# Windowed attention and depthwise convolution on eight cores: softmax weights kept in fp32 up to the broadcast matmul, in place of two fp16 parts

## The chip, the cores and the metric

The kernel runs on the 8 NeuronCores of one Trainium2 chip. The batch of 32 images is divided, 4 images to a core, and the cores exchange nothing. The time is the device time of the slowest core in microseconds (us).

## The reference, cut to what matters

```python
# x: (32, 56, 56, 96); 12 heads of 8 channels; 3x3 windows at stride 2, padding 1
xn = groupnorm(x)
v = xn @ W_v
x_pool = xn.reshape(b, 28, 2, 28, 2, c).mean(axis=(2, 4))
a = (x_pool @ W_a + b_a).reshape(b, 28*28, 12, 9, 9)
a = softmax(a * scale, axis=-1)                  # 9 rows of 9 weights for each window and head
out = einsum('bnpqk,bnpkd->bnpqd', a, v_patches) # 9x9 weights times the window's 9 values
y = fold(out)                                    # overlapping windows are added up
x = x + (y @ W_o + b_o)
x = x + depthwise_conv3x3(groupnorm(x), sign(w))
```

## The kernel before, in words

Channels lie on partitions. A core computes its four images as three and a third: image 0 is "shared", its 12 heads are split into three groups of 4 ("riders"), and each group rides along with images 1, 2 and 3, so that 96 channels and 32 rider channels fill 128 lanes. The riders' softmax weights go to DRAM (`part_stash`) and are read back into the spare rows of `stack`. Each image is worked on in two halves of 14 window rows (`h` = 0, 1).

For one half the steps are, by their names in the tables: `log` (TensorE matmul, 9 of them) and `logr` (its eviction with bias into `att`, weights k innermost), `max`, `sub`, `exp`, `sum`, `inv` (softmax, in thirds and ninths of the rows), then `up` (L989, ScalarE: the reciprocal times 4096), `mul` (L590: the probabilities, in place in `att`), `high` (L621 or L623: a copy to fp16, `parts[0]`) and `low` (L599: the remainder, to fp16, `parts[1]`). `stash` (L748) or `stack` (L734, L739) are the DMAs that move both parts on: `stack` puts them under each other on partitions, 36 rows of each part for three head groups of window rows, a copy shifted by one column, and the riders' rows (`xstack`, L772).

The fold and the einsum are done together. There are 64 terms in a half, two to a slot, 32 slots (`g` runs to 63 over both halves of an image). `bcast` (L1227) multiplies `stack` by a 0/1 selection matrix `sel` so that each of the 128 lanes gets its head's weight for 392 pixels; because both fp16 parts are among the 128 contracted rows, one fp16 matmul adds them up. Eight terms of a half need two matmuls, as their window rows are spread over two pieces of `stack`: 432 matmuls for 384 terms. `product` (L1105, VectorE) multiplies the slot's two broadcast terms with the values in `VAL`; `pre` (L886, GpSimd) adds the two products of 125 of the 192 slots; `add` (L1244, TensorE, fp32) multiplies by `W_o` and sums in PSUM bank `acc`. Only two `bc` buffers exist, so `bcast` of slot g waits for `product` of slot g-2; products have four buffers.

```python
after(pe, ("product", *neighbour(i, g, -2)))
for a in range(2):
    _, _, _, who = TERMS[2 * s + a]
    for n, ((si, qi, ki), (sj, qj, kj), which) in enumerate(who):
        last = nc.tensor.matmul(
            banks(i, g)[0:LANES, a, 0:UNIT], sel[:, which, :],
            stack[h][:, qi, ki * TAPS + kj, si:si + HALF, sj:sj + WIN],
            start=(n == 0), stop=(n == len(who) - 1))
```

The order on each of the five queues is written out by hand in five tables (`SYNC`, `TENSOR`, `SCALAR`, `VECTOR`, `GPSIMD`), a step per entry; `after` makes a step wait on semaphores for its inputs and buffers. Work on the next half's softmax is interleaved with the products of this half. After the last product come the rest of the convolution (taps on VectorE, GpSimd and, at L1264, TensorE) and the stores.

Of the kernel before, what the change touches and what calls it, by code (L numbers as in the profile page):

```python
# [10 lines left out]
WIN = SIDE // 2  # L11
# [48 lines left out]
PARTS = 2  # L60
VARIANTS = TAPS + 1
MAIN = PARTS * VARIANTS * HEADS
STACKED = MAIN + PARTS * VARIANTS * RIDERS
SELS = TAPS + 1
PART_UP = 4096.0
# [33 lines left out]
log:0.0.5 in:1.4 log:0.0.6 in:1.5 in:1.2 log:0.0.8 in:1.6 log:0.0.7 in:1.1 ga0:1 gb0:1 V:0.0.0-1 log:1.0.0-8  # L99
V:0.0.2-3 log:0.1.0-4 V:1.0.0-3 log:0.1.5-6 V:0.1.0-3 log:0.1.7-8 in:2.3 in:2.6 log:1.1.0-4 V:1.1.0-1 bcast:1.0-1  # L100
V:1.1.2-3 log:1.1.5-6 bcast:1.2 log:1.1.7 bcast:1.3 add:1.0 bcast:1.4 add:1.1 bcast:1.5 add:1.2 bcast:1.6 add:1.3
bcast:1.7 add:1.4 bcast:1.8 add:1.5 log:1.1.8 add:1.6 bcast:1.9 add:1.7 bcast:1.10 add:1.8 bcast:1.11 add:1.9
bcast:1.12 add:1.10 bcast:1.13 add:1.11 bcast:1.14 add:1.12 bcast:1.15 in:2.1 bcast:1.16 addb:1.12 bcast:1.17
add:1.13 in:2.0 add:1.14 bcast:1.18 add:1.15 bcast:1.19 add:1.16 in:2.2 add:1.17 bcast:1.20 add:1.18 bcast:1.21
add:1.19 bcast:1.22 in:2.5 in:2.4 bcast:1.23 add:1.20 bcast:1.24 add:1.21 ga0:2 bcast:1.25 add:1.22 bcast:1.26
add:1.23 bcast:1.27 add:1.24 bcast:1.28 add:1.25 bcast:1.29 add:1.26 gb0:2 bcast:1.30 add:1.27 addb:1.27 add:1.28
bcast:1.31 add:1.29 log:2.0.0-1 add:1.30 log:2.0.2 add:1.31 log:2.0.3-8 V:2.0.0-3 log:2.1.0-2 bcast:1.32 log:2.1.3
bcast:1.33 log:2.1.4 bcast:1.34 log:2.1.5 add:1.32 log:2.1.6 bcast:1.35 log:2.1.7 add:1.33 bcast:1.36 log:2.1.8
bcast:1.37 add:1.34 bcast:1.38 add:1.35 bcast:1.39 add:1.36 bcast:1.40 add:1.37 in:3.6 add:1.38 bcast:1.41 in:3.0
bcast:1.42 in:3.3 add:1.39 bcast:1.43 add:1.40 bcast:1.44 add:1.41 bcast:1.45 add:1.42 bcast:1.46 add:1.43  # L110
# [12 lines left out]
add:2.36 bcast:2.39 add:2.37 bcast:2.40 out:1.3 log:3.1.1 add:2.38 bcast:2.41 log:3.1.2 add:2.39 bcast:2.42 add:2.40
bcast:2.43 add:2.41 bcast:2.44 log:3.1.3 add:2.42 bcast:2.45 log:3.1.4-5 add:2.43 bcast:2.46 add:2.44 log:3.1.6
bcast:2.47 log:3.1.7 addb:2.44 bcast:2.48 add:2.45 bcast:2.49 add:2.46 bcast:2.50 add:2.47 bcast:2.51 add:2.48
bcast:2.52 add:2.49 bcast:2.53 add:2.50 bcast:2.54 add:2.51 bcast:2.55 out:1.4 bcast:2.56 add:2.52 out:1.5 add:2.53
bcast:2.57 add:2.54 bcast:2.58 add:2.55 log:3.1.8 add:2.56 bcast:2.59 add:2.57 bcast:2.60 add:2.58 bcast:2.61
add:2.59 bcast:2.62 out:1.6 bcast:2.63 addb:2.59 add:2.60 bcast:3.0 add:2.61-62 bcast:3.1 in:4.6 bcast:3.2 add:2.63
in:4.1 in:4.5 V:3.1.0 add:3.0 V:3.1.1 add:3.1 bcast:3.3 add:3.2 bcast:3.4 ga1:2 V:3.1.2-3 in:4.2 bcast:3.5-6 add:3.3
gb1:2 bcast:3.7 add:3.4 in:4.3 add:3.5 bcast:3.8 in:4.0 bcast:3.9 add:3.6 bcast:3.10 add:3.7 bcast:3.11 add:3.8  # L130
bcast:3.12 add:3.9 bcast:3.13 add:3.10 bcast:3.14 add:3.11 bcast:3.15 add:3.12 bcast:3.16 in:4.4 bcast:3.17
addb:3.12 add:3.13-14 bcast:3.18 add:3.15 bcast:3.19 add:3.16 bcast:3.20 add:3.17 bcast:3.21 add:3.18 bcast:3.22
add:3.19 bcast:3.23 ow:4.0 bcast:3.24 add:3.20 bcast:3.25 add:3.21-22 bcast:3.26 add:3.23 bcast:3.27 add:3.24
bcast:3.28 add:3.25 ow:4.1 add:3.26 bcast:3.29 add:3.27 bcast:3.30-31 addb:3.27 add:3.28 bcast:3.32 add:3.29
bcast:3.33 add:3.30 bcast:3.34 add:3.31 bcast:3.35 ow:4.2 out:2.0 bcast:3.36 add:3.32-33 bcast:3.37 add:3.34
bcast:3.38 add:3.35 bcast:3.39 add:3.36 bcast:3.40 add:3.37 bcast:3.41 add:3.38 bcast:3.42 add:3.39 bcast:3.43
add:3.40 bcast:3.44 add:3.41 bcast:3.45 add:3.42 bcast:3.46 add:3.43 bcast:3.47 add:3.44 bcast:3.48 ow:4.3 addb:3.44
bcast:3.49 add:3.45 out:2.1 add:3.46 bcast:3.50 add:3.47 bcast:3.51 add:3.48 bcast:3.52 add:3.49 bcast:3.53 add:3.50
bcast:3.54 add:3.51 bcast:3.55 ow:4.4 bcast:3.56 add:3.52 out:2.2 add:3.53 bcast:3.57 add:3.54 bcast:3.58 add:3.55
bcast:3.59 add:3.56 bcast:3.60 add:3.57 bcast:3.61 add:3.58 bcast:3.62 add:3.59 bcast:3.63 ow:4.5 addb:3.59 add:3.60  # L140
out:2.3 add:3.61 ow:4.6 add:3.62 out:2.4 add:3.63 warm:3.0-4 ga1:3 warm:3.5-6 ow:4.7 out:2.5 warm:3.7-12 gb1:3
warm:3.13 out:2.6 warm:3.14-16 ga1:4 warm:3.17-20 conv:3.1.0 conv:3.0.0 conv:3.1.1 gb1:4 conv:3.0.1 conv:3.1.2
conv:3.0.2 conv:4.3.0 out:3.0 conv:4.3.1 out:3.1 conv:4.3.2 out:3.2 warm:3.21-22 out:3.3 warm:3.23-29 out:3.4
warm:3.30-33 out:3.5-6 out:4.0-6
# [4 lines left out]
sq0:1.0-1 exp:0.0.0-1 gb0r:1 normed:0.0 exp:0.0.2 up:0.0.0 pnorm:1.0 Vr:0.0.1 logr:1.0.0 up:0.0.1 high:0.0.0  # L149
logr:1.0.2-3 up:0.0.2 high:0.0.1 logr:1.0.5 high:0.0.2 logr:1.0.7-8 pnorm:0.1 Vr:0.0.2-3 normed:1.0 logr:0.1.0-1  # L150
exp:1.0.0-1 logr:0.1.3 exp:1.0.2 logr:0.1.4 Vr:1.0.0-2 up:1.0.0 Vr:1.0.3 normed:0.1 up:1.0.1-2 logr:0.1.5-6 Vr:0.1.0
high:1.0.2 high:1.0.1 startx:1 logr:0.1.8 pnorm:1.1 inr:2.3 inr:2.6 logr:1.1.0-2 exp:0.1.0 exp:0.1.2 exp:0.1.1
# [115 lines left out]
def build_program(nc, x, W_v, W_a, b_a, W_o, b_o, w_conv, ident, group, select, out, part_stash, value_stash,  # L268
# [4 lines left out]
    with ctx:  # L273
# [389 lines left out]
        def first_part(eng, engine, step):  # L663
            _, i, h, n = step
            if i < 2:

                eng.wait_ge(pads_zero, N_PADS)

# [684 lines left out]
```

## Time and profile before

| | us |
|---|---|
| median of 3 runs | 559.07 (558.99 to 561.13) |
| the profiled execution, slowest core | 560.3 (its span; no other time of it is given) |
| the eight cores' spans in it | 554.7 to 560.3 |
| TensorE busy | 449.5 (80%) |
| VectorE busy | 477.8 (85%) |
| ScalarE busy | 352.1 (63%) |
| GpSimd busy | 397.6 (71%) |

Busy time is the union of the instructions' spans on an engine. On TensorE a matmul's span reaches beyond the point at which the next one may begin, so a busy PE is not a full PE; the start-to-start times in a timeline tell what a matmul occupies. An fp32 matmul of the program stands in the trace as two MATMUL records, an fp16 matmul as one. The loop of this text is the stretch from the first `bcast` (114.2 us) to the last `add` (its record ends at 501.5 us); the head lies before it, the tail behind it.

### The profile page before, as it was taken

How to read it: one execution, taken by the hardware profiler on the slowest of the kernel's cores; microseconds unless marked ns; L12 is line 12 of the kernel's file. 1: busy time of each engine (PE TensorE's matmuls, PEld its weight loads, DVE VectorE, ACT ScalarE, POOL GpSimd, SP SyncE). 2: the span in 40 equal slices, each digit the busy share in tenths (PEclk: the TensorE clock that was granted, in tenths of full speed). 3: DMA queues.
4: the chain of work that ended last, by engine and by line, in shares of the span. 5: the costliest groups of instructions: out<-in, count | busy, mean ns of one | idle time of the engine just before them, and what ended most of it. 6: DMA issues, size and time to landing. Idle time of an engine off the chain costs nothing.

```text
span 560.3 us, 5958 instructions; the slowest of 8 cores (554.7 to 560.3 us)
## 1 busy us (share of the span) xinstructions
PE 449.5 (80%) x1616; PEld 236.9 (42%) x1616; DVE 477.8 (85%) x549; ACT 352.1 (63%) x483; POOL 397.6 (71%) x397
## 2 busy tenths in 40 slices
PE   5855496888856778896978998888977999989972
PEld 3632131334423324452434554444443555556461
DVE  4029999979838866999988999999999999997996
ACT  5597878724472875555687767763696443258774
POOL 5016757557909744879687899897878899981884
PEclk9886856579995877999998999999999999999985
DMA  6320251700453350115222222004412500110022
GB/s 145 79 85 0 74 141 40 181 25 0 78 98 50 70 120 5 37 40 141 39 39 64 69 53 53 13 5 105 105 33 63 128 7 15 32 32 26 13 84 78
DMA packets 24537, 34.52 MB, mean 62 GB/s; under 512 B 3624, under 2 KB 23024, under 8 KB 24368
## 3 DMA queue, kind: packets, MB, share of 16 engines
q1 hardware_dynamic: 24504, 34.14, 26.3%
q8 instruction: 13, 0.21, 0.2%
q14 instruction: 20, 0.16, 0.1%
HBM read 12.54 MB, written 10.29 MB: 41 GB/s over the span
## 4 chain that ended last, share of the span: by engine, by line
PE 32%; DVE 15%; POOL 13%; issue 11%; DMA 6%; ACT 4%; SPq 2%; DVEq 0%; ACTq 0%; POOLq 0%
PE acc L1244 14%; PE bc L1227 7%; DVE prod L1105 6%; POOL prod L886 5%; DMA part_stash<-part 4%; PE bc L1264 4%; PE side L1203 4%; POOL att L590 3%; POOL part L599 3%; DMA stack<-part 2%; DVE strip L1134 2%; ACT part L621 2%; POOL att L583 2%; DVE acc L1134 2%; PE side L1185 1%
## 5 line engine op out<-in xcount | busy, mean ns | idle before, releaser
L1244 PE MATMUL acc<-prod,wo 128*128 128x392 f32 x518 | 209.6, 507 | 14.4 <-POOL prod L886 8.0
L1105 DVE TENSOR_TENSOR prod<-bc,VAL 128x784 f32<-128x784 f32 x192 | 180.1, 961 | 11.7 <-PE bc L1227 10.0
L886 POOL TENSOR_TENSOR prod<-prod 128x392 f32<-128x392 f32 x125 | 130.8, 1058 | 25.4 <-DVE prod L1105 24.8
L1227 PE MATMUL bc<-stack,sel 128*128 128x392 f16 x432 | 108.8, 344 | 34.7 <-DVE prod L1105 27.4
L1244 PEld LDWEIGHTS acc<-prod,wo 128*128 128x128 f32 x518 | 93.8, 193 | 64.2 <-POOL prod L886 18.2
L893 POOL TENSOR_TENSOR X<-X,signed 96x448 f32<-96x448 f32 x80 | 92.7, 1161 | 13.8 <-ACT X L1014 7.7
L1227 PEld LDWEIGHTS bc<-stack,sel 128*128 128x128 f16 x432 | 39.7, 100 | 113.6 <-DVE prod L1105 49.3
L599 POOL TENSOR_TENSOR part<-att,part 108x504 f16<-108x504 f32 (+1 forms) x36 | 57.9, 1617 | 30.8 <-ACT part L621 17.1
L1022 ACT ACTIVATE signed<-XP,taps 96x448 f32<-96x448 f32 x72 | 47.2, 662 | 39.5 <-POOL X L893 39.0
L1203 PE MATMUL side<-pooled,wa 96*108 96x392 f32 (+1 forms) x108 | 57.3, 645 | 13.2 <-ACT VAL L621 6.1
L621 ACT ACTIVATE part<-att 108x1260 f16<-108x1260 f32 (+1 forms) x21 | 50.8, 2431 | 20.9 <-DVE att L590 13.6
L612 ACT ACTIVATE att<-side,ba 108x392 f32<-108x392 f32 (+1 forms) x50 | 47.0, 978 | 22.3 <-PE side L1203 21.8
L1080 DVE TENSOR_REDUCE top<-att 108x140 f32<-108x1260 f32 (+1 forms) x24 | 33.3, 1410 | 30.5 <-ACT att L612 30.5
L590 POOL TENSOR_TENSOR att<-att,top 108x504 f32<-108x504 f32 (+1 forms) x39 | 39.8, 1034 | 25.0 <-ACT top L989 24.9
L599 DVE TENSOR_TENSOR part<-att,part 108x252 f16<-108x252 f32 (+1 forms) x36 | 43.6, 1235 | 14.6 <-DMA part_stash<-part 9.2
L583 POOL TENSOR_TENSOR att<-att,top 108x504 f32<-108x504 f32 (+1 forms) x43 | 44.5, 1051 | 9.4 <-DVE top L1080 9.4
L1211 PE MATMUL side<-XN,wv 96*96 96x392 f32 (+1 forms) x64 | 37.3, 708 | 11.2 <-ACT XN L612 4.5
L1134 DVE SCALAR_TENSOR_TENSOR strip<-XP,taps,strip 96x448 f32<-96x448 f32 x63 | 42.7, 678 | 1.5 <-ACT strip L1007 1.2
L984 ACT ACTIVATE att<-att 108x1260 f32<-108x1260 f32 (+1 forms) x24 | 28.6, 1216 | 17.3 <-POOL att L583 9.8
L590 DVE TENSOR_TENSOR att<-att,top 108x504 f32<-108x504 f32 (+1 forms) x33 | 35.3, 1095 | 4.2 <-ACT top L989 4.1
L1203 PEld LDWEIGHTS side<-pooled,wa 96*108 96x108 f32 x108 | 21.0, 214 | 39.1 <-ACT att L612 15.8
L1086 DVE TENSOR_REDUCE top<-att 108x140 f32<-108x1260 f32 (+1 forms) x24 | 33.3, 1400 | 0.5 <-ACT att L984 0.5
(113 smaller groups left out, 582.2 us busy)
## 6 DMA issues: line engine op xcount, KB each, us to landing
tok_in<-in_x SPq DMA_DIRECT2D x35, 168.0 KB, 3.5
stack<-part SPq DMA_DIRECT2D x18, 275.3 KB
out<-tok_out SPq DMA_DIRECT2D x28, 168.0 KB, 2.1
stack<-part SPq DMA_DIRECT2D x18, 256.9 KB
part_stash<-part SPq DMA_DIRECT2D x6, 275.3 KB
stack<-part_stash SPq DMA_DIRECT2D x18, 91.8 KB
part_stash<-part SPq DMA_DIRECT2D x6, 256.9 KB
stack<-part_stash SPq DMA_DIRECT2D x18, 85.6 KB
```

The source lines that it names most:

```text
L583: ins.tensor_tensor(att[b][:, c, :], att[b][:, c, :], over_taps(top[b][:, c]), ALU.subtract).then_inc(done(engine, step), 1)
L590: ins.tensor_tensor(att[b][:, c, :], att[b][:, c, :], over_taps(top[b][:, c]), ALU.mult).then_inc(done(engine, step), 1)
L599: ins.tensor_tensor(low, a4(i, h)[:, :, r], high, ALU.subtract).then_inc(done(engine, step), 1)
L621: ins = nc.scalar.activation(to, source, ACT.Identity)
L886: nc.gpsimd.tensor_tensor(p[:, 0, :], p[:, 0, :], p[:, 1, :], ALU.add).then_inc(done("gpsimd", ("pre",)), 1)
L893: nc.gpsimd.tensor_tensor(y, y, signed[:, pool_taps.index((i, part, n)) % 2, :, :], ALU.add).then_inc(done("gpsimd", ("ptap",)), 1)
L1022: nc.scalar.activation(signed[:, m % 2, :, :], around(i, part, t), ACT.Identity, scale=sg[:, t:t + 1]).then_inc(done("scalar", ("signed",) ...
L1105: nc.vector.tensor_tensor(prod[:, slot_no(i, g) % PRODUCTS, :, :].rearrange("c a (i j) -> c a i j", j=WIN), b, v, ALU.mult).then_inc(done( ...
L1134: nc.vector.scalar_tensor_tensor(home(i)[:, rows_of_strip(part), :] if last else y, around(i, part, t), sg[:, t:t + 1], y, ALU.mult, ALU.a ...
L1203: nc.tensor.matmul(bank[0:QN, 0:ROWS[h] * WIN], wa[:, k, :, :], pooled[:, 0:ROWS[h], :], start=True, stop=True).then_inc(done("tensor", (" ...
L1227: last = nc.tensor.matmul(banks(i, g)[0:LANES, a, 0:UNIT], sel[:, which, :], stack[h][:, qi, ki * TAPS + kj, si:si + HALF, sj:sj + WIN], s ...
L1244: last = nc.tensor.matmul(acc[0:LANES, 0:UNIT], wo[:, :], prod[:, slot_no(i, g) % PRODUCTS, a, :], start=first, stop=s == LAST[c] and a == ...
```

## The change

The softmax weights stay in fp32. `mul` now reads `att` and writes the one buffer `part` (k outermost) directly; `up`, `high` and `low` are gone from all tables. `stack` is fp32, and its 128 rows are two groups of 64: the 27 pieces (three window-row groups times nine weights) are placed in 14 slots of group A and 13 of group B (`PLACE`, `RUNS`, `SHIFTED`), in such a way that two pieces that one term adds up share a slot. So each of the 384 terms is one fp32 matmul, with one of twelve selection matrices. `TENSOR` is unchanged; the other tables lose the removed steps, and in `SYNC` the two halves of each `stack`, `stash` and `xstack` become one step.

```diff
-PARTS = 2
 VARIANTS = TAPS + 1
-MAIN = PARTS * VARIANTS * HEADS
+GROUP_ROWS = 64
+SLOTS_A, SLOTS_B = 14, 13
+PLACE = {(0, k): (0, k) for k in range(KK)}
+PLACE |= {(1, k): (0, KK + k) if k < 5 else (1, KK + k - 5) for k in range(KK)}
+PLACE |= {(2, k): (1, k - 6) if k >= 6 else (1, 3 + k) for k in range(KK)}
+RUNS = [(0, 0, 9, 0, 0), (1, 0, 5, 0, 9), (1, 5, 4, 1, 9), (2, 6, 3, 1, 0), (2, 0, 6, 1, 3)]
+SHIFTED = [(0, 0, 3, 0, 2), (1, 0, 1, 0, 11), (1, 3, 2, 1, 9), (2, 6, 1, 1, 2), (2, 0, 2, 1, 5)]
...
-        sel = sb("sel", [STACKED, SELS, LANES], F16)
+        sel = sb("sel", [2 * GROUP_ROWS, 3 * VARIANTS, LANES])
...
-        parts = [sb(f"part{p}", [QN, KK, ROWS[0], GRID], F16) for p in range(PARTS)]
-        stack_n = TAPS * KK * (HALF + 1) * GRID
-        stack_flat = [sb(f"stack{h}", [STACKED, stack_n + stack_n % 2], F16) for h in range(2)]
+        part = sb("part", [QN, KK, ROWS[0], GRID])
+        stack = [sb(f"stack{h}", [2 * GROUP_ROWS, SLOTS_A, HALF, GRID]) for h in range(2)]
...
         def times_inverse(eng, ins, engine, step):
             _, i, h, k = step
-            after(eng, ("up", i, h, k // THIRDS))
-            c, b = columns_of(h, k), buffer(i, h)
-            ins.tensor_tensor(att[b][:, c, :], att[b][:, c, :], over_taps(top[b][:, c]),
+            after(eng, ("inv", i, h, k // THIRDS), moved(*half_before(i, h)))
+            r = rows_of(h, k)
+            t = top[buffer(i, h)][:, columns_of(h, k)].rearrange("r (i j) -> r i j", j=WIN)
+            ins.tensor_tensor(part[:, :, r, 0:WIN], a4(i, h)[:, :, r],
+                              bass.AP(t.tensor, t.offset, [t.ap[0], [0, KK], *t.ap[1:]]),
                               ALU.mult).then_inc(done(engine, step), 1)
-
-        def second_part(eng, ins, engine, step):
-            _, i, h, k = step
-            after(eng, ("high", i, h, k // THIRDS), moved(*half_before(i, h), 1))
-            r = rows_of(h, k)
-            low, high = (parts[p][:, :, r, 0:WIN] for p in (1, 0))
-            ins.tensor_tensor(low, a4(i, h)[:, :, r], high, ALU.subtract).then_inc(done(engine, step), 1)
...
-            def restack(i, h, p):
+            def restack(i, h):
...
-                after(sp, *(each("low", i, h, n=NINTHS) if p else each("high", i, h, n=THIRDS)),
-                      ("bcast", own_before(i), (h + 1) * SLOTS - 1))
-                for q in range(TAPS):
-                    sp.dma_start(stack[h][p * PN:(p + 1) * PN, q, :, 0:ROWS[h], :],
-                                 parts[p][q * PN:(q + 1) * PN, :, 0:ROWS[h], :]).then_inc(stacked[h][p], DMAS)
...
+                after(sp, *each("mul", i, h, n=NINTHS), ("bcast", own_before(i), (h + 1) * SLOTS - 1))
+                for qi, k, n, g, s in RUNS:
+                    r0, nr = piece_rows(h, qi)
+                    sp.dma_start(stack[h][g * GROUP_ROWS:g * GROUP_ROWS + PN, s:s + n, 0:nr, :],
+                                 part[qi * PN:(qi + 1) * PN, k:k + n, r0:r0 + nr, :]).then_inc(stacked[h], DMAS)
...
-            def scaled_up(i, h, n):
-                after(act, ("inv", i, h, n))
-                t = top[buffer(i, h)][:, columns_of(h, n, THIRDS)]
-                nc.scalar.activation(t, t, ACT.Identity, scale=PART_UP).then_inc(done("scalar", ("up",)), 1)
...
                 after(pe, ("product", *neighbour(i, g, -2)))
                 for a in range(2):
                     _, _, _, who = TERMS[2 * s + a]
-                    for n, ((si, qi, ki), (sj, qj, kj), which) in enumerate(who):
-                        last = nc.tensor.matmul(
-                            banks(i, g)[0:LANES, a, 0:UNIT], sel[:, which, :],
-                            stack[h][:, qi, ki * TAPS + kj, si:si + HALF, sj:sj + WIN],
-                            start=(n == 0), stop=(n == len(who) - 1))
+                    _, (sj, _, _), which = who[0]
+                    group, slot = PLACE[who[0][0][1], who[0][0][2] * TAPS + who[0][1][2]]
+                    heads = sel[:, (2 if len(who) == 2 else group) * VARIANTS + which, :]
+                    last = nc.tensor.matmul(banks(i, g)[0:LANES, a, 0:UNIT], heads, stack[h][:, slot, :, sj:sj + WIN],
+                                            start=True, stop=True)
```

The queue of SyncE, which issues all DMAs, around the stash of the shared image's second half (`stash:0.1`, the rows `part_stash<-part`). Before:

```order
L778 DMA VAL<-value_stash 32x1829
L748 DMA part_stash<-part 36x9x406 x3
L786 DMA sum_stash<-XN 32x392
L724 DMA tok_in<-in_x 112x384
L772 DMA stack<-part_stash 4x27x406 x3
L772 DMA stack<-part_stash 4x9x405
L724 DMA tok_in<-in_x 112x384
L748 DMA part_stash<-part 36x9x406 x3
```

In the change:

```order
L770 DMA VAL<-value_stash 32x1829
L778 DMA sum_stash<-XN 32x392
L703 DMA tok_in<-in_x 112x384 x2
L728 DMA part_stash<-part 36x9x377
L728 DMA part_stash<-part 36x5x406
L728 DMA part_stash<-part 36x4x406
L728 DMA part_stash<-part 36x3x406
L728 DMA part_stash<-part 36x6x406
L735 DMA part_stash<-part 12x3x376
```

The first part's stash stood ahead of a store of riders' sums (`xstore:1.0.0`) and of a load; now the whole stash stands behind that store and two loads.

VectorE at the boundary between the two halves of image 1: from slot 31's `product` (the row `prod<-bc,VAL`) to the next half's `max` (TENSOR_REDUCE). Before:

```order
L1105 TENSOR_TENSOR prod<-bc,VAL 128x784
L1092 RECIPROCAL top<-top 108x140
L1092 RECIPROCAL top<-top 108x112
L590 TENSOR_TENSOR att<-att,top 108x504
L590 TENSOR_TENSOR att<-att,top 108x252
L590 TENSOR_TENSOR att<-att,top 108x504
L590 TENSOR_TENSOR att<-att,top 108x252
L1115 TENSOR_TENSOR X_1<-acc,X_1 96x14x28
L623 CAST part<-att 108x9x4x28
L599 TENSOR_TENSOR part<-att,part 108x9x2x28 x2
L599 TENSOR_TENSOR part<-att,part 108x9x28 x2
L1080 TENSOR_REDUCE top<-att 108x140 x2
```

In the change:

```order
L1091 TENSOR_TENSOR prod<-bc,VAL 128x784
L1078 RECIPROCAL top<-top 108x140
L1078 RECIPROCAL top<-top 108x112
L587 TENSOR_TENSOR part<-att,top 108x9x2x28
L587 TENSOR_TENSOR part<-att,top 108x9x28
L587 TENSOR_TENSOR part<-att,top 108x9x2x28
L587 TENSOR_TENSOR part<-att,top 108x9x28
L1101 TENSOR_TENSOR X_1<-acc,X_1 96x14x28
L1066 TENSOR_REDUCE top<-att 108x140 x2
```

The cast and the four subtractions are gone; the four multiplications write `part` themselves.

## Rows read from the trace of the kernel before

**Rows 1.** The page: TensorE's granted clock in 40 slices of 14 us.
```profile
PEclk9886856579995877999998999999999999999985
```

**Rows 2.** Six half-images, tail: length; busy PE, PEld, DVE, ACT, POOL; clock; DMA.
```profile
114.20:212.30 98.10, 74.20 (x232) 35.20 (x233) 72.75 (x75) 52.47 (x65) 62.27 (x57) 0.85 0.34 61
212.30:273.60 61.30, 52.86 (x201) 27.46 (x202) 57.73 (x59) 34.94 (x47) 47.56 (x45) 0.96 0.20 54
273.60:333.70 60.10, 53.42 (x200) 28.80 (x199) 54.56 (x66) 44.69 (x62) 49.90 (x51) 0.97 0.26 55
333.70:398.40 64.70, 56.47 (x209) 29.49 (x210) 63.77 (x65) 37.39 (x48) 55.19 (x53) 1.00 0.23 54
398.40:455.10 56.70, 49.25 (x197) 25.39 (x196) 55.72 (x66) 39.16 (x50) 49.19 (x51) 1.00 0.31 67
455.10:501.50 46.40, 46.06 (x189) 26.29 (x188) 46.05 (x63) 17.87 (x29) 45.86 (x45) 1.00 0.07 20
501.50:560.30 58.80, 43.01 (x196) 28.64 (x194) 49.64 (x78) 41.81 (x72) 32.28 (x37) 0.84 0.17 51
```

**Rows 3.** Groups by line and form: count, busy us, mean ns, idle before.
```profile
L1244 PE MATMUL acc<-prod,wo 128*128 128x392 f32 x518 | 209.6, 507 | 14.4 <-POOL prod L886 8.0 <-DVE X L1115 3.7 <-ACT XN L1001 1.8
L1105 DVE TENSOR_TENSOR prod<-bc,VAL 128x784 f32<-128x784 f32 x192 | 180.1, 961 | 11.7 <-PE bc L1227 10.0 <-PE acc L1244 1.1
...
L1227 PE MATMUL bc<-stack,sel 128*128 128x392 f16 x432 | 108.8, 344 | 34.7 <-DVE prod L1105 27.4 <-issue 7.0
```

**Rows 4.** Timeline of TensorE in a dense stretch of the loop: start, us, what.
```profile
318.20 0.51 PE L1227 MATMUL bc<-stack,sel 128*128 128x392 f16 x2
318.55 1.48 PE L1244 MATMUL acc<-prod,wo 128*128 128x392 f32 x4
319.86 0.51 PE L1227 MATMUL bc<-stack,sel 128*128 128x392 f16 x2
```

**Rows 5.** Busy us in the loop of logits (L1203), values (L1211) and input transposes (L1177).
```profile
114.20:501.50 387.30, 37.36 (x80) 14.36 (x80) 0.95 0.25 54
...
114.20:501.50 387.30, 18.20 (x36) 6.49 (x36) 0.95 0.25 54
...
114.20:501.50 387.30, 10.10 (x76) 8.34 (x76) 0.95 0.25 54
```

**Rows 6.** Timeline of the DMA queue and of GpSimd around the second stash.
```profile
154.13 3.29 SPq L748 DMA_DIRECT2D part_stash<-part  x3
...
168.06 1.94 SPq L772 DMA_DIRECT2D stack<-part_stash  x3
...
168.13 3.11 POOL L599 TENSOR_TENSOR part<-att,part 108x504 f16<-108x504 f32 x2 [13.78 <-DMA part_stash<-part]
```

**Rows 7.** Timeline of the DMA queue at the boundary of image 1's halves, and VectorE's next product.
```profile
192.09 0.85 SPq L734 DMA_DIRECT2D stack<-part  x1
...
206.46 0.78 SPq L739 DMA_DIRECT2D stack<-part  x1
...
213.33 0.97 DVE L1105 TENSOR_TENSOR prod<-bc,VAL 128x784 f32<-128x784 f32 x1 [3.48 <-PE bc L1227]
```

**Rows 8.** Busy us of the removed `low` (L599: VectorE, GpSimd), head and loop.
```profile
0.00:114.20 114.20, 13.36 (x12) 11.90 (x6) 0.72 0.36 93
114.20:212.30 98.10, 4.49 (x6) 18.02 (x12) 0.85 0.34 61
212.30:501.50 289.20, 25.71 (x18) 27.94 (x18) 0.99 0.22 51
```

**Rows 9.** Timeline of the head: `sel`'s load, first logits, last stack DMA, first broadcast.
```profile
6.31 0.42 SPq L806 DMA_DIRECT2D sel<-select  x1
...
22.81 3.11 PE L1203 MATMUL bc<-pooled,wa 96*108 96x420 f32 x4 [2.79 <-ACT pooled L612]
...
110.45 0.80 SPq L739 DMA_DIRECT2D stack<-part  x1
...
114.19 1.46 PE L1227 MATMUL bc<-stack,sel 128*128 128x392 f16 x4 [3.22 <-issue]
```

More of the change, by code:

```diff
@@ L644, in logits @@
                 eng.wait_ge(weights_in, DMAS * N_W)
-            after(eng, *each("low", *half_before(i, h, 2), n=NINTHS))
+            after(eng, *each("mul", *half_before(i, h, 2), n=NINTHS))
             bank = bank_of(eng, "log", i, h, k)
@@ L661, in values @@
                    bank[0:CH, 0:(r1 - r0) * SIDE].rearrange("c (r w) -> c r w", w=SIDE))
[L663 to L667, printed above, removed]
-            after(eng, *(("mul", i, h, k) for k in ninths_of(n)), moved(*half_before(i, h), 0))
-            r = rows_of(h, n, THIRDS)
-            copied(engine, step, parts[0][:, :, r, 0:WIN], a4(i, h)[:, :, r])
         scratch = [step for step in programs["scalar"] if step[0] in ("sq0", "sq1", "sum1")]
@@ L745, in stash @@
-            def stash(i, h, p):
-                after(sp, *(each("low", i, h, n=NINTHS) if p else each("high", i, h, n=THIRDS)))
-                for q in range(TAPS):
-                    sp.dma_start(part_stash[h, p][:, q, :, 0:ROWS[h], :],
-                                 parts[p][q * PN:(q + 1) * PN, :, 0:ROWS[h], :]).then_inc(stashed[h][p], DMAS)
+                after(sp, *each("mul", i, h, n=NINTHS), ("bcast", own_before(i), (h + 1) * SLOTS - 1))
[3 more added lines that the diff above has]
+                                 part[qi * PN:(qi + 1) * PN, k:k + n, r0:r0 + nr, :]).then_inc(stacked[h], DMAS)
@@ new lines, in restack @@
+                for qi, k, n, g, s in SHIFTED:
+                    r0, nr = piece_rows(h, qi)
+                    row, m = g * GROUP_ROWS + PN, nr * GRID - 1
+                    to = stack[h][row:row + HEADS, s:s + TAPS * n - 2:TAPS]
+                    of = part[qi * PN:qi * PN + HEADS, k:k + TAPS * n - 2:TAPS]
+                    sp.dma_start(to.rearrange("r s i j -> r s (i j)")[:, :, 0:m],
+                                 of.rearrange("r s i j -> r s (i j)")[:, :, r0 * GRID + 1:r0 * GRID + 1 + m],
+                                 ).then_inc(stacked[h], DMAS)
@@ L780, in store_riders @@
             def store_riders(i, h, c):
-                after(sp, ("xout", i, h, c), *(each("low", i, 1, n=NINTHS) if i == TAIL - 1 else ()))
+                after(sp, ("xout", i, h, c), *(each("mul", i, 1, n=NINTHS) if i == TAIL - 1 else ()))
                 rows = slice(RIDERS * DIM * (i - 1), RIDERS * DIM * i)
@@ L828, in _ @@
             nc.gpsimd.memset(eps[:, :], 1e-5).then_inc(pads_zero, 1)
-            for p in range(PARTS):
-                nc.gpsimd.memset(parts[p][:, :, :, WIN:GRID], 0.0).then_inc(pads_zero, 1)
+            nc.gpsimd.memset(part[:, :, :, WIN:GRID], 0.0).then_inc(pads_zero, 1)
             for h in range(2):
@@ L905, in rim_of_tail @@
             def rim_of_tail(i, _):
-                after(pool, *each("low", TAIL - 1, 0, n=NINTHS))
+                after(pool, *each("mul", TAIL - 1, 0, n=NINTHS))
                 then(nc.gpsimd.memset(tail_p[:, 0:PAD_P:PAD_P - 1, :], 0.0))
@@ L1216, in broadcast @@
                 if s == 0:
-                    after(pe, *each("stack", i, h, n=PARTS), *each("xstack", i, h, n=PARTS))
+                    after(pe, ("stack", i, h), ("xstack", i, h))
                     if i == 1:
```

395 lines of the change are left out of this document (195 added, 200 removed).

## The prediction

> **What bounds the kernel now.** I read the page's slices of the granted clock first, then the busy times by stage, then the groups by line, and last the timeline where a wait or a spacing decides. The six half-images of the loop take 98.1, 61.3, 60.1, 64.7, 56.7 and 46.4 us, 387.3 in all [rows 2]. From 333.7 us on VectorE is busy 165.5 of 167.8 us: it and TensorE share the bound there, and in the last half-image TensorE's records cover 46.06 of 46.4 us, GpSimd's 45.86, VectorE's 46.05. The first half-image is no such stretch: TensorE 74.2 of 98.1 us.
>
> How full TensorE really is, the spacing of its records tells. In a dense stretch a slot's pair of fp16 broadcasts starts at 318.20, the next matmul at 318.55: the pair occupies 0.35 us though its records cover 0.51. Four fp32 records, that is two matmuls of the same 392 columns, run from 318.55 to 319.86: 1.31 us [rows 4]. All eight weight and data passes of both kinds are inside those numbers. So in the loop TensorE does 192 x 0.35 + 48 x 0.17 = 75 us of broadcasts (432 matmuls, 48 over the pairs), 518 x 0.328 = 170 us of `add` [rows 3], and the rest: logits, values and input transposes are busy 37.4 + 18.2 + 10.1 us [rows 5], less 0.16 us of overhang for each of their 77 steps 53 us, with some 7 us (an estimate) for output transposes and the eight matmuls of the tail image 60. That is 305 us of work in 387, so 82 us are idle. The granted clock is at one of two levels, 1.2 or 2.4 GHz; the loop is at the upper one but for parts of the first three half-images (means 0.85, 0.96, 0.97) [rows 1, 2].
>
> **The change part by part.** *The broadcast.* 384 fp32 matmuls in place of 432 fp16 ones. No row shows a broadcast in fp32, but `add` is the same form: 128 rows by 128 columns, 392 moving columns, weights loaded anew for each record. I take its 1.31 us a pair. Against 0.35 that is +0.96 x 192 = 184 us, less the 48 matmuls that merging saves, 48 x 0.17 = 8: **+176 us of TensorE work**, 29.4 in each half-image. The ends: fp16's price (then -8 us) and 1.31 plus the two weight loads uncovered; I take the row of equal form, and since 1.31 holds its loads already, I keep only +0.05 us a pair (10 us) above it. The Trainium skill (Perfetto Trace Analysis, Engine Utilization) gives fp32 in low and high parts half the output rate. Read as the price of a whole matmul, that would add some 50 us of work rather than 176; each fp32 record here does run at half the fp16 rate, but there are two of them to a matmul, so the row says four times, and the row decides.
>
> *What idle time absorbs.* TensorE's order is unchanged, so the work adds straight on wherever TensorE is full, and first eats the 82 us of idle time elsewhere. With the new broadcast a slot costs TensorE 481/192 = 2.5 us on average, and the `product` it waits for 0.96 us [rows 3]. A bcast needs the product two slots back, so even VectorE's blocks of 4 us between products are mostly covered. What stays idle, by place:
> - First half-image, half clock. The head ends at the lower level and the first 5 us of the loop stay there, and some of the gap at its end: 5 us.
> - First half-image, the one buffer `part`. `mul` of (1,1) must wait until all of `stash:0.1` has landed, and the order puts that stash behind two loads that wait for TensorE's transposes at slot 17. Today the second part's stash is issued from 154.13 and has landed at 168.06; GpSimd waits 13.8 us for it [rows 6]. In the change TensorE has about 42 us of work up to that place and reaches it some 47 us after the first broadcast; ten issues and landing cost 14 to 17 us (today three issues cost 13.9), while TensorE has five slots, 12 us, that need nothing from it. Stall 5.5 us, between 0 and 12. Behind the waiting `mul` stand `pre` of slot 20 and `product` of slot 21.
> - Boundary to (1,1)->`bcast` of slot 32. Today the stack DMAs begin at 192.09, the last issues at 206.46 and the product follows at 213.33: 21 us [rows 7], behind `high` and `low`. In the change one chain of product, two reciprocals and four multiplications (about 7 us), ten issues of 0.8 us and 3 to 5 of landing, 19 us, against 13 us of logits and values that TensorE has to do there: stall 7 us, between 3 and 14.
> - The other five half-images: a dense one today loses 2%, of 80 us 1.6; with the odd block of VectorE or a wait for logits I take 3.4 each: 17 us, between 5 and 35.
>
> Together 34.5 us stay of 82, so 47.5 are absorbed: **loop +176 - 47.5 = +128.5 us**. It then lasts 516 us, of which TensorE works 481.
>
> *Steps removed.* `low` was 43.6 us of VectorE and 57.9 us of GpSimd, of these 13.4 and 11.9 in the head [rows 8]; with `high` and `up` gone from ScalarE too. In the loop these engines no longer set the time, so this is worth nothing beyond what the boundary above holds. If TensorE were not the bound, it would be the gain. In the head it is on the path: VectorE's logits evictions, and by them TensorE's transposes and the SyncE queue, stand behind `low`. I expect 10 us off that, and lose about 5, since the stack of (1,0) is now one step behind both loads, with ten issues of 0.8 us and all its data landing after them, where today only three pairs remained; the last is issued at 110.45 and the first broadcast starts at 114.19 [rows 9]. **Head -5 us**, between -12 and +3.
>
> *`mul`* now reads with a stride and writes `part`, as `low` did. By the totals `low` took GpSimd 57.9 us in 36 and VectorE 43.6 in 36 [rows 8], 1.6 and 1.2 us each, of which a plain `mul` costs most already; at most 0.5 us more in 39 GpSimd steps. TensorE covers it: 0. Without that cover it would be 20 us of GpSimd. It also waits for the half before to be stacked; but for (1,1), priced above, that lands many slots ahead.
>
> *DMAs.* `stack` has 10 issues in place of 12, `stash` 10 for 6, `xstack` 9 or 13 for 8. The queue is never late for a broadcast but at the two places above; in 2.5 us a slot it has more room than today. The larger `sel` (786 KB for 128) is issued at 6.31 and needed at 22.81 [rows 9]; even at the 67 GB/s of the busiest half-image [rows 2] its extra 0.66 MB takes 10 us: 0. Tail: the same steps after the last product, 58.8 us [rows 2]: 0.
>
> **Sum**, against the profiled execution's 560.3 us (the only time given of it, 1.2 above the median of the runs shown): 560.3 + 128.5 - 5 = 683.8, and for a median some 1 less: **683 us**.
>
> **The rivals.**
> 1. *More stalls* (0.13). All of a half's weights must be stacked before its first broadcast and `part` is free only then. If at each of the six boundaries that chain is late by some 6 us, the loop is 552 us: **720**. For it: 21 us at one boundary today [rows 7]; against: the later steps stand 8 and more slots, 20 us, ahead of their use.
> 2. *The granted clock falls* (0.04). Eight cores with TensorE full of fp32 work may draw more than is granted. Rows: the last half-image is 99% covered at a mean of 1.00, on the lines of `add` for the most part [rows 2, 4], which speaks against. At the mean of the first half-image today, 0.85 [rows 2], 481 us of work would be 85 more: **769**. The Trainium skill (TensorE: Matmul & The Clock Gate, Part 1) tells of a limiter that gives a die 13 of 16 clock pulses when three of its cores run dense matmuls; by that the time would be some 795. No row of this trace shows such a level.
> 3. *The other side: cheap broadcasts* (0.04). If a 0/1 selection in fp32 streamed at fp16's pace, TensorE would have 8 us less to do, and VectorE, full from 333.7 us, would be rid of 25.7 us of `low` after 212.3 us [rows 8], the boundary of some 9, the head of 5: 560 - 40 = **520**. It decides at a pair below 0.6 us. For it: the removed work is on the engine that is full today. Against: four records in 1.31 us [rows 4]; the data path does not know the values.
>
> **How the numbers follow.** The forecast (0.78) has its own range 662 to 712: the low end with 17 us of idle kept, and head -10; the high end with 10 us of uncovered loads, 15 more of stalls and head +0. The remaining 0.01 is for an unforeseen equal time. The range **660 to 722** takes in rival 1. Chances: faster by over 0.5% (about what a measurement of this kernel can tell from no change) 0.04, within it 0.01, slower 0.95.
>
> **What would show it.** Right: in the loop broadcast pairs start-to-next 1.31 us apart, 768 records of L1215; TensorE's records cover 95% and more of every half-image but the first; the half-images from the second on take 77 to 88 us; VectorE busy near 60% there, with waits for `bc`; granted clock 1.00 after the first boundary; first broadcast at 102 to 117 us; a wait of GpSimd for `part_stash` near slot 20. Wrong: pairs well under 1.31 us (rival 3), a mean clock below 0.95 after slot 32 (rival 2), or TensorE waiting for `stack` at several boundaries (rival 1).

## The result, and the profile after

The change takes 682.78 us (median of 4 runs, 682.55 to 683.22) against 559.03 (558.08 to 561.13) of the kernel before: 1.220 times as long, 95% interval 1.217 to 1.223. The forecast was 683. In some executions, of the kernel before and of two variants, the cores of one die show a lower mean granted clock and the time is longer (the worst on record is one of 752.7 us, with four cores at 0.82 to 0.83 and the other four at 0.93); the ratios leave such executions out, and none of them was profiled.

The stages of the profiled execution on its slowest core (length; busy time of PE, PEld, DVE, ACT, POOL, each with its count; granted clock; DMA share and GB/s). The first six are the half-images of the loop, cut at the same steps as [rows 2], the seventh is the tail:

```profile
111.00:224.10 113.10, 99.69 (x288) 53.23 (x288) 65.76 (x67) 41.52 (x55) 47.78 (x45) 0.91 0.23 53
224.10:304.00 79.90, 79.88 (x257) 46.15 (x258) 51.59 (x54) 26.95 (x40) 43.46 (x43) 0.97 0.16 40
304.00:384.40 80.40, 80.40 (x255) 46.29 (x254) 50.08 (x61) 38.67 (x58) 43.67 (x46) 1.00 0.17 41
384.40:468.00 83.60, 83.60 (x265) 48.20 (x264) 60.11 (x62) 29.63 (x41) 48.82 (x48) 1.00 0.17 42
468.00:545.70 77.70, 76.63 (x254) 43.91 (x253) 51.12 (x60) 31.86 (x46) 44.69 (x46) 1.00 0.20 46
545.70:621.30 75.60, 75.59 (x244) 43.95 (x243) 47.94 (x62) 16.81 (x28) 46.06 (x44) 1.00 0.04 12
621.30:681.30 60.00, 44.48 (x197) 29.72 (x195) 49.92 (x78) 41.81 (x72) 31.70 (x37) 0.82 0.17 50
```

The loop went from 387.3 to 510.3 us, +123.0; the head from 114.2 to 111.0; the tail from 58.8 to 60.0. From the second half-image on TensorE's records leave 1.1 us of 397.2 uncovered. VectorE, which was busy 165.5 of 167.8 us in the last three half-images of before [rows 2], is now busy 159.2 of 236.9, and what it waits for is above all the broadcast. The groups by line and form (count, busy us, mean ns, idle before and its releasers):

```profile
L1215 PE MATMUL bc<-stack,sel 128*128 128x392 f32 x768 | 290.8, 503 | 14.9 <-DMA stack<-part 11.1 <-DVE prod L1091 3.7
L1230 PE MATMUL acc<-prod,wo 128*128 128x392 f32 x518 | 202.6, 493 | 0.7 <-DVE X L1101 0.7
L1091 DVE TENSOR_TENSOR prod<-bc,VAL 128x784 f32<-128x784 f32 x192 | 186.1, 972 | 162.2 <-PE bc L1215 145.4 <-PE acc L1230 16.5
L1215 PEld LDWEIGHTS bc<-stack,sel 128*128 128x128 f32 x768 | 146.7, 194 | 122.1 <-DMA stack<-part 13.1 <-issue 6.8 <-DVE prod L1091 5.4
```

768 records for 384 terms, where [rows 3] had 432. VectorE's idle time ahead of `product` was 11.7 us and is 162.2. The spacing, from TensorE's timeline in the fourth half-image (start, us, what):

```profile
434.46 1.48 PE L1215 MATMUL bc<-stack,sel 128*128 128x392 f32 x4
435.77 1.48 PE L1230 MATMUL acc<-prod,wo 128*128 128x392 f32 x4
437.09 1.48 PE L1215 MATMUL bc<-stack,sel 128*128 128x392 f32 x4
```

A pair of fp32 broadcasts through the 0/1 matrix occupies 1.31 us from its start to the next, the same as two `add` matmuls with full weights. From 230 us to the end of the loop TensorE's mean granted clock is 1.00, the upper of its two levels (2.4 GHz); in the 5.9 us before that it is 0.55.

Where TensorE does stand still is the first half-image. Timelines of TensorE, the DMA queue, GpSimd and VectorE there, and of TensorE at the boundary to the second half-image:

```profile
167.40 0.93 PE L1163 MATMUL side<-idn,tok_in 112*96 112x112 f32 x8
171.88 2.98 PE L1215 MATMUL bc<-stack,sel 128*128 128x392 f32 x4 [3.55 <-DVE prod L1091]
```
```profile
156.81 6.61 SPq L728 DMA_DIRECT2D part_stash<-part  x5
163.46 4.88 SPq L735 DMA_DIRECT2D part_stash<-part  x5
...
205.05 8.24 SPq L713 DMA_DIRECT2D stack<-part  x5
213.33 5.62 SPq L720 DMA_DIRECT2D stack<-part  x5
```
```profile
169.92 3.15 POOL L587 TENSOR_TENSOR part<-att,top 108x504 f32<-108x504 f32 x2 [7.90 <-DMA part_stash<-part]
```
```profile
169.88 1.06 DVE L587 TENSOR_TENSOR part<-att,top 108x504 f32<-108x504 f32 x1 [5.26 <-DMA part_stash<-part]
170.86 0.96 DVE L1091 TENSOR_TENSOR prod<-bc,VAL 128x784 f32<-128x784 f32 x1
```
```profile
224.12 2.98 PE L1215 MATMUL bc<-stack,sel 128*128 128x392 f32 x4 [4.65 <-DMA stack<-part]
```

The first DMA of the stash is issued at 156.81, behind the two loads, the last ends at 168.34. `mul` waits for it until 169.92 on GpSimd and 169.88 on VectorE; slot 23's broadcast waits for the product at 170.86, which stands behind VectorE's `mul`. The broadcast's four records span 2.98 us, twice the usual 1.48: after its idle time TensorE was at 1.2 GHz. At the boundary the ten stack DMAs need 13.9 us to issue and the next broadcast starts at 224.12, 27.5 us after the last record of slot 31's (which ends at 195.14 + 1.48 = 196.62).

### The profile page after: what moved, and what is told of

It is laid out like the page before. It is cut to its first block, busy times and chain, and to the rows that moved or that the text cites. A ratio compares the mean times of both kernels' runs of the same rounds, so it can differ in the third digit from the quotient of the medians.

```text
span 681.3 us, 6482 instructions; the slowest of 8 cores (676.1 to 681.3 us)
## 1 busy us (share of the span) xinstructions
PE 610.5 (90%) x1952; PEld 346.2 (51%) x1952; DVE 444.7 (65%) x510; ACT 298.0 (44%) x438; POOL 353.4 (52%) x360
## 4 chain that ended last, share of the span: by engine, by line
PE 61%; DVE 4%; SPq 2%; issue 1%; DMA 1%; ACT 1%; DVEq 0%; ACTq 0%
PE bc L1215 31%; PE acc L1230 20%; PE bc L1250 3%; PE side L1189 2%; DVE strip L1120 1%; PE side L1197 1%; DVE acc L1120 1%; PE side L1171 1%; SPq L713 1%; PE bc L1268 1%; DMA stack<-part 1%; PE side L1258 1%; PE side L1163 1%; DVE part L587 1%; SPq L720 1%
## 5 line engine op out<-in xcount | busy, mean ns | idle before, releaser
L1215 PE MATMUL bc<-stack,sel 128*128 128x392 f32 x768 | 290.8, 503 | 14.9 <-DMA stack<-part 11.1
L1091 DVE TENSOR_TENSOR prod<-bc,VAL 128x784 f32<-128x784 f32 x192 | 186.1, 972 | 162.2 <-PE bc L1215 145.4
L1215 PEld LDWEIGHTS bc<-stack,sel 128*128 128x128 f32 x768 | 146.7, 194 | 122.1 <-DMA stack<-part 13.1
L1230 PE MATMUL acc<-prod,wo 128*128 128x392 f32 x518 | 202.6, 493 | 0.7 <-DVE X L1101 0.7
L884 POOL TENSOR_TENSOR X<-X,signed 96x448 f32<-96x448 f32 x80 | 92.0, 1152 | 17.5 <-ACT X L1000 7.7
L587 POOL TENSOR_TENSOR part<-att,top 108x504 f32<-108x504 f32 (+1 forms) x39 | 53.5, 1389 | 32.3 <-DVE top L1078 15.2
L1189 PE MATMUL side<-pooled,wa 96*108 96x392 f32 (+1 forms) x108 | 51.0, 583 | 9.1 <-ACT att L602 5.5
L987 ACT ACTIVATE XN<-acc 32x392 f32<-32x392 f32 x24 | 11.8, 490 | 102.4 <-PE acc L1230 102.1
L575 POOL TENSOR_TENSOR att<-att,top 108x504 f32<-108x504 f32 (+1 forms) x43 | 42.3, 1003 | 25.7 <-DVE top L1066 25.6
L587 DVE TENSOR_TENSOR part<-att,top 108x504 f32<-108x504 f32 (+1 forms) x33 | 37.8, 1172 | 5.4 <-DMA part_stash<-part 5.3
L926 ACT ACTIVATE X<-side 96x448 f32<-96x448 f32 x21 | 20.4, 995 | 28.1 <-PE side L1163 27.8
L1163 PE MATMUL side<-idn,tok_in 112*96 112x112 f32 x140 | 22.0, 293 | 8.6 <-DMA tok_in<-in_x 5.8
```

What stands on the lines that cost most here:

```text
L575: ins.tensor_tensor(att[b][:, c, :], att[b][:, c, :], over_taps(top[b][:, c]), ALU.subtract).then_inc(done(engine, step), 1)
L587: ins.tensor_tensor(part[:, :, r, 0:WIN], a4(i, h)[:, :, r], bass.AP(t.tensor, t.offset, [t.ap[0], [0, KK], *t.ap[1:]]), ALU.mult).then_in ...
L884: nc.gpsimd.tensor_tensor(y, y, signed[:, pool_taps.index((i, part, n)) % 2, :, :], ALU.add).then_inc(done("gpsimd", ("ptap",)), 1)
L1091: nc.vector.tensor_tensor(prod[:, slot_no(i, g) % PRODUCTS, :, :].rearrange("c a (i j) -> c a i j", j=WIN), b, v, ALU.mult).then_inc(done( ...
L1189: nc.tensor.matmul(bank[0:QN, 0:ROWS[h] * WIN], wa[:, k, :, :], pooled[:, 0:ROWS[h], :], start=True, stop=True).then_inc(done("tensor", (" ...
L1215: last = nc.tensor.matmul(banks(i, g)[0:LANES, a, 0:UNIT], heads, stack[h][:, slot, :, sj:sj + WIN], start=True, stop=True)
```

## The experiments

Two theories. **Main:** the fp32 broadcasts' streaming time on TensorE is the cost, 0.66 us a term; removed steps and waits count only in the head and at two places of the first half-image. **Rival:** the waits for the one buffer `part` and for whole stacks set the time.

**The broadcast read as bf16, all else as in the change.**

```diff
-                    last = nc.tensor.matmul(banks(i, g)[0:LANES, a, 0:UNIT], heads, stack[h][:, slot, :, sj:sj + WIN],
-                                            start=True, stop=True)
+                    moving = stack[h][:, slot, :, sj:sj + WIN]
+                    heads, moving = (t.bitcast(mybir.dt.bfloat16)[..., 1::2] for t in (heads, moving))
+                    last = nc.tensor.matmul(banks(i, g)[0:LANES, a, 0:UNIT], heads, moving, start=True, stop=True)
```

> The change with every broadcast matmul reading the upper 16 bits of the same fp32 buffers as bf16 (the weights lose their lower bits; all DMAs, buffers, steps and orders are those of the change). Main theory (TensorE's streaming of fp32, 1.31 us a pair, is the cost): a pair takes 0.35 us, 184 us of work go, the loop is bound as before by VectorE and TensorE together, with VectorE relieved: 515 to 550 us. Rival (waits for the one buffer part and for whole stacks are the cost): over 650 us.

Measured 541.06 us, 0.963 of the kernel before (0.957 to 0.969). Its timeline has the pair at 0.37 us:

```profile
440.59 0.53 PE L1217 MATMUL bc<-stack,sel 128*128 128x392 bf16 x2
440.96 1.48 PE L1231 MATMUL acc<-prod,wo 128*128 128x392 f32 x4
```

Buffers, DMAs, waits and orders are those of the change; only the passes through TensorE are fewer, and some 140 us go. The rival, which had over 650 us, falls.

**Half of it: only the first term of a slot as bf16.** The edit puts `if a == 0:` ahead of the line that makes the two views.

> The change with the first term of each slot read as bf16 in the same way, the second in fp32: 0.83 us a pair (0.65 + 0.17), 92 us of work less than the change. Main theory: TensorE stays the bound in the later half-images, idle time comes back in the first ones: 600 to 620 us, so more than half of the saving of the full version's is there already. If the price were a matter of waits or of a fixed cost per slot: within 10 us of the change's 683.

Measured 601.15 us, 1.067 (1.059 to 1.075). Loops of the three profiled executions: 510.3 with fp32, 428.2 with one term, 368.1 with both as bf16. Its timeline has the pair at 0.84 us, so each step takes some 90 us of work away (192 pairs, 0.47 us each). The first 90 us give 82 us back, the second 90 only 60: TensorE is left behind as the bound and other waits come up. Half-images of the half version, in the same columns as above:

```profile
213.80:279.00 65.20, 64.93 (x224) 36.76 (x225) 52.97 (x54) 26.96 (x40) 43.59 (x42) 0.95 0.19 48
279.00:344.00 65.00, 65.00 (x224) 37.08 (x223) 49.52 (x61) 38.46 (x58) 44.38 (x47) 1.00 0.20 50
...
479.70:540.10 60.40, 60.38 (x213) 34.82 (x212) 47.47 (x62) 17.36 (x30) 46.08 (x45) 1.00 0.05 15
```

At 0.84 us a pair TensorE is still covered from end to end in these three; in the fourth and fifth half-image its records leave 2.0 and 2.6 us open.

**The other way round: the kernel before, with TensorE's load of the change.** Each term's fp16 matmuls are issued again until there are four, for the same result:

```diff
-                    for n, ((si, qi, ki), (sj, qj, kj), which) in enumerate(who):
-                        last = nc.tensor.matmul(
-                            banks(i, g)[0:LANES, a, 0:UNIT], sel[:, which, :],
-                            stack[h][:, qi, ki * TAPS + kj, si:si + HALF, sj:sj + WIN],
-                            start=(n == 0), stop=(n == len(who) - 1))
+                    for again in range(4 // len(who)):
+                        for n, ((si, qi, ki), (sj, qj, kj), which) in enumerate(who):
+                            last = nc.tensor.matmul(
+                                banks(i, g)[0:LANES, a, 0:UNIT], sel[:, which, :],
+                                stack[h][:, qi, ki * TAPS + kj, si:si + HALF, sj:sj + WIN],
+                                start=(n == 0), stop=(n == len(who) - 1))
```

> The kernel before, with each term's fp16 broadcast written four times over (two pieces: twice), 1536 matmuls in place of 432, the same result: TensorE has the change's load (0.66 us a term), while up, high, low, two parts and the old order of DMAs stay. Main theory: the load alone makes the change's time, and the removed steps are worth only what lies in the head and at the boundary: 683 to 698 us. If removing up, high and low is worth their VectorE and GpSimd time: 710 us and more. If the load is not the cause: below 640.

Measured 693.02 us, 1.233 (1.227 to 1.239), from a kernel that has none of the change's edits. Its first, second and last half-image:

```profile
114.80:221.50 106.70, 101.41 (x417) 53.24 (x418) 71.30 (x75) 50.67 (x64) 61.79 (x57) 0.92 0.30 56
221.50:301.90 80.40, 80.40 (x385) 45.80 (x386) 58.82 (x60) 36.27 (x49) 47.31 (x47) 0.98 0.16 41
...
548.80:626.20 77.40, 77.38 (x372) 44.20 (x371) 47.94 (x62) 16.75 (x28) 46.02 (x44) 1.00 0.04 12
```

And its pair of broadcasts in the last one:

```profile
560.66 1.54 PE L1228 MATMUL bc<-stack,sel 128*128 128x392 f16 x8
562.04 0.82 PE L1245 MATMUL acc<-prod,wo 128*128 128x392 f32 x2
```

The loop is 511.4 us against 510.3. So under a full TensorE, removing `up`, `high` and `low` is worth next to nothing in the loop. The later half-images are 0.5 to 1.8 us longer than the change's (77.4 against 75.6 in the last), but that is no price of the removed steps: TensorE's records cover them, and the pair of this kernel occupies 1.38 us, not 1.31, which makes 2.2 us in 32 slots. In the last half-image, in which no softmax runs any more, VectorE is busy 47.94 us in both kernels, and the 1.8 us are there all the same. The first half-image is the shorter one (106.7 against 113.1), as the change has its longer stash and stack there (with both moves in the queue, below, it takes 103.6 to 105.2). Outside the loop the profiled executions differ by 3.8 us in the head (114.8 against 111.0) and by 5.2 in the tail (65.2 against 60.0); the steps of the tail are the same, and the mean granted clock in it is 0.77 against 0.82.

**The merged pieces alone.** In the change, the 48 terms that add up two pieces issue their fp32 matmul twice (`for again in range(len(who)):` around it), as if the pieces did not share a slot.

> The change with the 48 merged terms' fp32 matmul issued twice (same result), as if two pieces of a term didn't share a slot: 48 x 0.66 = 31.5 us of TensorE work more. Main theory (TensorE full in five of six half-images, 8 such terms in each): 25 to 32 us over the change. Rival (waits set the loop): under 10 us.

Measured 716.82 us, beside the change's 684.03 on the same chip (1.275, 1.269 to 1.280, against 1.217): +32.8 us, just above the 25 to 32 expected and close to 48 x 0.66 = 31.5. The change itself, once more:

> The change itself once more, as the yardstick for the three variants that run beside it on this chip: all theories 1.21 to 1.23 of the kernel before.

It measured 684.03 us, 1.217 (1.213 to 1.221), as expected.

**The first stall: the stash ahead of the store and the loads.**

```diff
-xstore:1.0.0 load:3.1 load:3.0 stash:0.1 load:3.2 xstack:1.1
+stash:0.1 xstore:1.0.0 load:3.1 load:3.0 load:3.2 xstack:1.1
```

> The change with SyncE's stash of the shared image's second half ahead of the store and the two loads, where its first part stood before. Theory: the stall at slot 23 (3.6 us on TensorE in the change's trace, and half clock for the matmuls behind it) is the queue's order alone: 3 to 6 us below the change. Rival (the landing, not the order, is late): 0 to 1.

Measured 677.55 us, 1.206 (1.202 to 1.211): 6.5 us below the change on the same chip, just above the 3 to 6 expected. TensorE's timeline at slots 22 and 23:

```profile
166.55 1.48 PE L1215 MATMUL bc<-stack,sel 128*128 128x392 f32 x4
167.87 0.93 PE L1163 MATMUL side<-idn,tok_in 112*96 112x112 f32 x8
168.64 1.50 PE L1215 MATMUL bc<-stack,sel 128*128 128x392 f32 x4
```

Slot 23 follows without idle time and its four records span 1.50 us, the upper clock. The stall was the queue's order.

**The second stall: the stack ahead of the riders' DMAs.**

```diff
-xval:2.0 xstack:2.0 xstore:1.0.3 stack:1.1 load:4.6
+xstore:1.0.3 stack:1.1 xval:2.0 xstack:2.0 load:4.6
```

> The change with SyncE's stack of image 1's second half ahead of the riders' values and stack of image 2 (10 DMAs). Theory: those 10 DMAs fill the queue, so that the stack's ten issues take 13.9 us in place of 8, and TensorE waits for them: 3 to 7 us below the change. Rival (the multiplications that the stack waits for, and its own bytes, are what is late): 0 to 2.

Measured 681.80 us, 1.214 (1.209 to 1.220). The difference of 2 us lies within the intervals, below the 3 to 7 expected, and the reason that I had given falls: with nothing of the riders ahead, the ten issues take no less time, 14.1 us against 13.1 in the repeated change.

```profile
206.11 7.81 SPq L713 DMA_DIRECT2D stack<-part  x5
213.97 6.26 SPq L720 DMA_DIRECT2D stack<-part  x5
```

The next broadcast started at 221.84, 24.1 us after slot 31's, where the repeated change had 27.8: 1.6 us behind the last issue, where the repeated change had 6.3. So the data land earlier, and the issue is no shorter. With both moves:

> The change (fp32) with both moves in SyncE's queue. If the two stalls are separate, as the stages say (5.9 us of the first half-image by the one move, some 4 by the other), the gains add: 7 to 10 us below the change, 1.20 of the kernel before. If the second move only shifts what the first frees: 5 to 6.

Measured 676.59 us, 1.203 (1.197 to 1.209): 7.4 below the 684.03 of the earlier chip, which doesn't decide between the sum and the first move alone. The stage itself does. From the first broadcast to slot 32's, over the eight cores of one profiled execution each, the repeated change takes 113.0 to 115.6 us (the change on its own chip 109.7 to 115.5), the second move 109.8 to 111.9, the first move 105.1 to 108.4, both (on another chip) 103.6 to 105.2. By the medians the second move is worth 3.5 us alone (2.0 against the change on its own chip) and 2.0 beside the first; the time of the whole kernel is too coarse to show it.

**A single fp16 part.** The remainder part is left out and the weights are rounded to fp16: `part`, `stack`, `sel` and `part_stash` of the change in fp16 (`F16` in four declarations).

> The change with part, stack, sel and the DRAM stash in fp16, a single part (the weights are rounded to fp16, the remainder part is left out): half the DMA bytes and fp16 matmuls. Main theory: like the bf16 view, 515 to 550 us, lower than it by 0 to 8 us where a stack or stash is waited for. If DMA bytes set the boundaries, lower by 15 us or more than the bf16 view.

Measured 521.66 us, 0.927 (0.922 to 0.933), so faster than both kernels, and 19 us below the bf16 view. That is more than the 8 us that I had given to the DMAs at most; the expectation had 15 us or more for the case that DMA bytes set the boundaries. The profiled spans are 516.6 and 542.3 us. Of these 25.7 us 12.6 lie in the head (101.1 for 113.7), 3.6 in the first half-image (87.3 for 90.9), 5.4 in the fourth (62.9 for 68.3) and 3.2 in the fifth (53.6 for 56.8). At the end of the fourth the bf16 view's TensorE waits 5.3 us for a `stack` DMA, and the fp16 part's does not. Its stack DMAs in the head and those of the bf16 view, which move fp32:

```profile
89.93 5.28 SPq L713 DMA_DIRECT2D stack<-part  x5
95.26 4.46 SPq L720 DMA_DIRECT2D stack<-part  x5
```
```profile
96.57 9.48 SPq L713 DMA_DIRECT2D stack<-part  x5
106.09 6.02 SPq L720 DMA_DIRECT2D stack<-part  x5
```

The same ten DMAs issue in 9.8 us with half the bytes and in 15.5 with all of them. `mul` did not get faster by its fp16 output: it is busy 45.7 us on VectorE and 54.9 on GpSimd, and in the bf16 view, which writes fp32, 40.0 and 55.5. In this single-part form, and with the two moves in the queue:

> The single fp16 part once more, beside its reordered form on this chip: 0.92 to 0.93 of the kernel before, by all theories.

> The single fp16 part with both moves in SyncE's queue (stash first, stack first). The trace of the single fp16 part has 10.0 us from slot 22 to slot 23, and the stash is what is late there. Theory: order alone, 5 to 9 us below the single part without the moves, so about 0.91 of the kernel before. Rival (with cheap broadcasts VectorE takes over the stall's time elsewhere): 0 to 3 us.

Measured 520.11 us, 0.924 (0.921 to 0.928), and 513.41 us, 0.912 (0.908 to 0.916): 6.7 us apart, within the 5 to 9 expected. The first half-image went from 86.0 to 77.5 us in the profiled executions, the others are equal within 0.3.

## Why the prediction was right, and where it was not

*The broadcast, +176 us.* The mechanism and the price held: 768 records, 1.31 us a pair against the 0.35 of [rows 4]. The extra 0.05 us a pair that I kept in the range for uncovered weight loads did not exist. By the Trainium skill's rule of half the rate for fp32 (Perfetto Trace Analysis, Engine Utilization), taken as the price of a whole matmul, the pair would be near 0.7 us; the pair at 0.84 of the half version gave 601 us, so such a price would have given less than that. The measured 1.31 us decides, and the row of equal form was the better guide.

*What idle time absorbs.* Predicted: 34.5 us stay idle and the loop is 516 us. Measured: 510.3. The total hides two errors of opposite sign. For the five later half-images I had kept 17 us; TensorE's records leave 1.1 us open. For the first I had kept 17.5 (half clock, stash, boundary), and it was some 28: the later five hold 396 of the 481 us of work, which leaves 85 for a stretch of 113.1 (an estimate). The stall at slot 23 came out as forecast in kind, 3.6 us without work and 1.5 at half clock behind it (6.5 us by the experiment, 5.5 forecast). But the boundary took 27.5 us, not 19, and with the 13 us of work that I had counted there the stall is 14.5, beyond the upper end of my 3 to 14: TensorE's records leave 9.2 us open, and the work took 18.3 us at a mean granted clock of 0.79. That the two errors nearly cancel, and that the head and the tail, 1.8 and 1.2 us longer than forecast, take up part of what is left, is luck; the broadcast's +176 us is not.

*The step that failed* is "ten issues of 0.8 us". It priced the stack's DMAs by single issues of the kernel before [rows 9], and took 8 us for ten; they take 13.9 at the boundary and 15.2 in the head. The first and last of [rows 7] are 14.4 us apart for twelve DMAs, of which a store between them takes 2.2, so 1.0 us each; the prediction had this figure and did not use it as a price. The experiment that cleared the queue ahead left the issue time as it was; halving the bytes cut it by a third. The other step that failed is the 3.4 us of idle time kept for each later half-image: a full TensorE left 0.2 on average.

*The head, -5 us.* Measured -3.2 on the profiled cores. VectorE loses `low` there (busy 68.2 us up to the first broadcast, before 77.6), and the stack's issues take most of that back. The first of the last six stack DMAs of before, and all ten of the change:

```profile
105.18 0.80 SPq L734 DMA_DIRECT2D stack<-part  x1
```
```profile
94.14 9.42 SPq L713 DMA_DIRECT2D stack<-part  x5
103.61 5.74 SPq L720 DMA_DIRECT2D stack<-part  x5
```

From 105.18 it was 9.0 us to the first broadcast, from 94.14 it is 16.8. So 11.0 us were won, where the prediction had 10, and 7.8 lost, where it had 5. Over all eight cores the first broadcast starts at 106.8 to 111.0 us (median 108.8), before at 113.7 to 115.3 (median 114.3): the slowest core has the latest start, and by the medians the gain is 5.5.

*`mul`, 0.* On GpSimd 504 columns took 1.61 us, before 1.23, within the 0.5 more that was forecast, and TensorE covers it.

*The tail, 0.* Measured +1.2, and the cores of the change differ by more than that (58.8 to 61.8 us).

*The signs.* Three of those given in advance were missed by a little: the last half-image took 75.6 us (77 to 88 were given), VectorE is busy 66% of the five later half-images ("near 60%"), and the granted clock reached 1.00 only some 6 us behind the first boundary.

*The rivals.* More stalls: only the two in the first half-image, not at every boundary. The granted clock: both levels occur, and no third in any core of any of the 13 profiled executions. The limiter of which the Trainium skill tells (TensorE: Matmul & The Clock Gate, Part 1) shows in none of them, although in the change TensorE is covered on all eight cores for 74.1 us and more of the last half-image's 75.6. Cheap broadcasts: the bf16 view is that rival made real. I had it at 520 us, and it took 541. Its gain was worked out as if VectorE's time were the only bound. The loop gained 19.2 us where I had some 35: 22.8 in the first three half-images, while the last three, where VectorE was full before, take 171.4 us against 167.8, and neither VectorE (158.3) nor TensorE (152.1) is full in them. What remains beside them is the stash (9.7 us from slot 22 to 23), waits for `stack`, and the fp32 stack in the head, which at 113.7 us gained 0.5 where I had 5.

What is not settled: what makes up the whole of the 19 us between the bf16 view and the fp16 part. `mul`'s narrower output is not it. That the bytes act through the issue is shown for the queue (5.8 us in the head) and fits the wait for `stack` in the fourth half-image (5.3 us), but not shown for the rest. Why the landing is earlier with the second move was not tested either.

## What to carry to other kernels

Price a matmul by start-to-start spacing of the same form and type in a full stretch, not by busy time: here 0.35 and 1.31 us a pair gave the largest term of the sum. Work removed from a busy engine was worth next to nothing here once the change had moved the bound elsewhere, and the two sides have to be summed by stage: the kernel before with such a load alone took 693.0 us, the change 682.8. A price for a DMA issue read from one alone didn't hold for ten in a row. And where two variants differ by little, the length of the stage on all cores can tell what the time of the slowest core can't.

## What the runs showed of the hardware

- The time that SyncE's queue takes to issue DMAs grew with their bytes: ten stack DMAs in a row took 10.9 to 15.5 us in fp32 and 9.2 to 10.1 us in fp16, with the same number of rows and pieces.
- An fp32 matmul of 392 columns occupied TensorE nearly as long as four fp16 ones: the pair 1.31 us, two times four 1.38 us, in loops of 510.3 and 511.4 us. The weight loads (194 ns for an fp32 record, 98 for an fp16 one, means) ran beside the matmuls, whose records left no gap in the full half-images.
- Reading bf16 at a stride of four bytes cost little: 0.37 us a pair, against 0.35 for packed fp16.
